# New instruction orders for TensorE, ScalarE, VectorE and SyncE in a two-layer kernel with gathered experts

## What was changed

The text of four plans is new; no function, tile, transfer or wait changes. Calls of the same stage keep their order. In the plan of TensorE, the `up` calls of batch 1 move from behind `add:0.5` to behind `add:0.2`; batch 1's last eighteen `max0` and its `nm0` stand ahead of `add:0.20` (before, `nm0:1.0` stood ahead of `add:0.22`). Batch 0's `max1:0.5`, `quant:0.0` and `sc1:0.0` to `sc1:0.3` stand ahead of `max0:2.3`, where they stood behind `max0:2.31`; twenty-four `max0` of batch 2 lie between `add:0.30` and `add:0.31`, twenty-four of batch 3 between `add:0.45` and `add:0.46`. `sc0:3.0` moves from ahead of `add:0.51` to ahead of `add:0.48`. At the end, `qkv1:3.0`, `qkv1:3.1`, `flip1:2.0` and `max1:3.0` move ahead of `add:0.62`, and `max1:3.1`, `proj1:2.0` and `nm1:3.0` ahead of `add:0.63`. ScalarE and VectorE get orders to match. SyncE issues `x:3.0` behind `stack0:1.0` in place of ahead of `store0:1.0`.

```diff
 PE_PLAN = """
...
-    down:0.1 keep:0.0 sim:0.1 add:0.0 add:0.1 max0:0.0 max0:0.1 max0:0.2 max0:0.3 max0:0.4 max0:0.5 add:0.2 max0:0.6 max0:0.7
-    max0:0.8 add:0.3 max0:0.9 max0:0.10 max0:0.11 max0:0.12 max0:0.13 max0:0.14 max0:0.15 max0:0.16 add:0.4 max0:0.17 max0:0.18
-    max0:0.19 max0:0.20 max0:0.21 norm0:1.1 add:0.5 up:1.4 up:1.5 up:1.6 up:1.7 add:0.6 max0:0.22 max0:0.23 max0:0.24 max0:0.25
...
-    norm0:2.1 add:0.14 proj0:0.0 up:2.4 up:2.5 up:2.6 up:2.7 add:0.15 down:2.1 max0:1.0 add:0.16 max0:1.1 max0:1.2 max0:1.3
-    max0:1.4 max0:1.5 add:0.17 max0:1.6 max0:1.7 max0:1.8 max0:1.9 max0:1.10 add:0.18 max0:1.11 max0:1.12 max0:1.13 max0:1.14
-    max0:1.15 max0:1.16 max0:1.17 max0:1.18 add:0.19 max0:1.19 max0:1.20 max0:1.21 max0:1.22 max0:1.23 max0:1.24 max0:1.25
-    max0:1.26 add:0.20 sim:2.0 max0:1.27 max0:1.28 max0:1.29 max0:1.30 max0:1.31 keep:2.0 norm1:0.0 qkv1:0.0 add:0.21 qkv1:0.1
...
-    up:3.7 add:0.29 max1:0.3 max1:0.4 down:3.1 max0:2.0 max0:2.1 max0:2.2 max0:2.3 add:0.30 max0:2.4 max0:2.5 max0:2.6 max0:2.7
-    max0:2.8 add:0.31 max0:2.9 max0:2.10 max0:2.11 max0:2.12 max0:2.13 max0:2.14 max0:2.15 max0:2.16 max0:2.17 max0:2.18
-    max0:2.19 max0:2.20 max0:2.21 max0:2.22 max0:2.23 max0:2.24 max0:2.25 add:0.32 add:0.33 max0:2.26 max0:2.27 max0:2.28
-    max0:2.29 max0:2.30 add:0.34 max0:2.31 sim:3.0 max1:0.5 quant:0.0 keep:3.0 nm0:2.0 add:0.35 sc1:0.0 sc1:0.1 nm1:0.1 pv1:0.0
...
-    add:0.43 qkv1:1.2 flip1:0.0 ctx0:2.0 max1:1.0 proj1:0.0 max1:1.1 flip0:2.0 add:0.44 proj0:2.0 max1:1.2 max0:3.0 max0:3.1
-    max0:3.2 add:0.45 max0:3.3 max0:3.4 max0:3.5 max0:3.6 max0:3.7 add:0.46 max0:3.8 max0:3.9 max0:3.10 max0:3.11 max0:3.12
-    max0:3.13 max0:3.14 max0:3.15 max0:3.16 max0:3.17 max0:3.18 max0:3.19 max0:3.20 max0:3.21 max0:3.22 max0:3.23 add:0.47
-    max0:3.24 max0:3.25 max0:3.26 max0:3.27 max0:3.28 max0:3.29 max0:3.30 max0:3.31 nm1:1.0 turnq:1.0 max1:1.3 add:0.48 add:0.49
-    max1:1.4 add:0.50 nm0:3.0 max1:1.5 quant:1.0 sc0:3.0 sc0:3.1 sc0:3.2 add:0.51 sc0:3.3 sc0:3.4 pv0:3.0 sc0:3.5 sc0:3.6
...
-    pv1:2.1 quant:2.0 nm1:2.1 ctx1:2.0 add:0.61 sc1:2.2 sc1:2.3 sc1:2.4 pv1:2.2 sc1:2.5 pv1:2.3 norm1:3.0 pv1:2.4 add:0.62
-    pv1:2.5 qkv1:3.0 qkv1:3.1 ctx1:2.1 add:0.63 max1:3.0 max1:3.1 flip1:2.0 proj1:2.0 nm1:3.0 norm1:3.1 qkv1:3.2 qkv1:3.3
...
+    down:0.1 keep:0.0 sim:0.1 add:0.0 add:0.1 max0:0.0 max0:0.1 max0:0.2 add:0.2 norm0:1.1 max0:0.3 max0:0.4 max0:0.5 up:1.4
+    up:1.5 up:1.6 up:1.7 add:0.3 max0:0.6 max0:0.7 max0:0.8 max0:0.9 max0:0.10 add:0.4 down:1.1 max0:0.11 max0:0.12 max0:0.13
+    max0:0.14 add:0.5 sim:1.0 max0:0.15 max0:0.16 max0:0.17 max0:0.18 max0:0.19 max0:0.20 max0:0.21 max0:0.22 add:0.6 max0:0.23
+    max0:0.24 max0:0.25 max0:0.26 max0:0.27 max0:0.28 max0:0.29 add:0.7 max0:0.30 max0:0.31 keep:1.0 sim:1.1 add:0.8 nm0:0.0
...
+    add:0.15 flip0:0.0 proj0:0.0 norm0:2.1 up:2.4 up:2.5 up:2.6 up:2.7 max0:1.0 max0:1.1 max0:1.2 add:0.16 max0:1.3 add:0.17
+    max0:1.4 down:2.1 max0:1.5 max0:1.6 max0:1.7 max0:1.8 add:0.18 max0:1.9 max0:1.10 max0:1.11 max0:1.12 max0:1.13 add:0.19
+    max0:1.14 max0:1.15 max0:1.16 max0:1.17 max0:1.18 max0:1.19 max0:1.20 max0:1.21 max0:1.22 max0:1.23 max0:1.24 max0:1.25
+    max0:1.26 max0:1.27 max0:1.28 max0:1.29 max0:1.30 max0:1.31 keep:2.0 norm1:0.0 sim:2.0 sim:2.1 qkv1:0.0 nm0:1.0 add:0.20
...
+    pv0:1.15 max1:0.2 add:0.26 ctx0:1.0 qkv0:2.0 flip0:1.0 add:0.27 nm1:0.0 turnq:0.0 max1:0.3 proj0:1.0 max1:0.4 add:0.28
+    max1:0.5 quant:0.0 sc1:0.0 sc1:0.1 nm1:0.1 add:0.29 pv1:0.0 pv1:0.1 sc1:0.2 sc1:0.3 max0:2.0 max0:2.1 max0:2.2 pv1:0.2
+    add:0.30 max0:2.3 max0:2.4 max0:2.5 max0:2.6 max0:2.7 pv1:0.3 max0:2.8 max0:2.9 max0:2.10 max0:2.11 max0:2.12 max0:2.13
+    max0:2.14 max0:2.15 max0:2.16 max0:2.17 max0:2.18 max0:2.19 max0:2.20 max0:2.21 max0:2.22 max0:2.23 max0:2.24 max0:2.25
+    max0:2.26 add:0.31 norm0:3.1 up:3.4 up:3.5 up:3.6 up:3.7 add:0.32 add:0.33 max0:2.27 max0:2.28 max0:2.29 max0:2.30 add:0.34
...
+    add:0.42 qkv1:1.2 sim:3.1 flip1:0.0 max1:1.0 ctx0:2.0 proj1:0.0 add:0.43 flip0:2.0 max1:1.1 proj0:2.0 max1:1.2 add:0.44
+    nm1:1.0 max0:3.0 max0:3.1 max0:3.2 max0:3.3 max0:3.4 max0:3.5 max0:3.6 max0:3.7 add:0.45 max0:3.8 max0:3.9 max0:3.10
+    max0:3.11 max0:3.12 max0:3.13 max0:3.14 max0:3.15 max0:3.16 max0:3.17 max0:3.18 max0:3.19 max0:3.20 max0:3.21 max0:3.22
+    max0:3.23 max0:3.24 max0:3.25 max0:3.26 max0:3.27 max0:3.28 max0:3.29 max0:3.30 max0:3.31 turnq:1.0 max1:1.3 max1:1.4
+    nm0:3.0 add:0.46 add:0.47 sc0:3.0 sc0:3.1 sc0:3.2 pv0:3.0 add:0.48 sc0:3.3 sc0:3.4 sc0:3.5 sc0:3.6 sc0:3.7 pv0:3.1 sc0:3.8
...
+    max1:2.1 flip1:1.0 max1:2.2 nm1:2.0 max1:2.3 add:0.57 proj1:1.0 max1:2.4 max1:2.5 sc1:2.0 add:0.58 pv1:2.0 sc1:2.1 pv1:2.1
+    nm1:2.1 add:0.59 sc1:2.2 turnq:2.0 sc1:2.3 add:0.60 pv1:2.2 quant:2.0 sc1:2.4 pv1:2.3 sc1:2.5 ctx1:2.0 pv1:2.4 pv1:2.5
+    add:0.61 norm1:3.0 ctx1:2.1 qkv1:3.0 qkv1:3.1 flip1:2.0 max1:3.0 add:0.62 max1:3.1 proj1:2.0 nm1:3.0 add:0.63 sc1:3.0
...
 DVE_PLAN = """
...
-    hs:3.5 hs:3.6 zs:0.30 acc:0.30 hs:3.7 max1:0.6 max1:0.7 max1:0.8 max1:0.9 dots:0.31 max0:2.0 max0:2.1 max0:2.2 max0:2.3
-    zs:0.31 acc:0.31 max0:2.4 max0:2.5 max0:2.6 max0:2.7 max0:2.8 dots:0.32 max0:2.9 max0:2.10 zs:0.32 max0:2.11 acc:0.32
-    max0:2.12 max0:2.13 max0:2.14 max0:2.15 max0:2.16 max0:2.17 dots:0.33 max0:2.18 max0:2.19 zs:0.33 max0:2.20 acc:0.33 mix:1.1
-    max0:2.21 max0:2.22 max0:2.23 res0:1.1 max0:2.24 dots:0.34 max0:2.25 zs:0.34 acc:0.34 max0:2.26 max0:2.27 max0:2.28
...
+    max1:0.11 acc:0.29 nm1:0.0 out1:0.0 lift1:0.1 dots:0.30 zs:0.30 acc:0.30 max0:2.0 max0:2.1 max0:2.2 dots:0.31 max0:2.3
+    max0:2.4 max0:2.5 max0:2.6 max0:2.7 max0:2.8 max0:2.9 max0:2.10 max0:2.11 max0:2.12 max0:2.13 max0:2.14 max0:2.15 max0:2.16
+    max0:2.17 max0:2.18 max0:2.19 max0:2.20 zs:0.31 max0:2.21 dots:0.32 acc:0.31 norm0:3.1 zs:0.32 max0:2.22 dots:0.33 acc:0.32
+    max0:2.23 zs:0.33 max0:2.24 max0:2.25 acc:0.33 max0:2.26 mix:1.1 dots:0.34 res0:1.1 hs:3.4 zs:0.34 norm1:1.0 hs:3.5 hs:3.6
+    acc:0.34 dots:0.35 hs:3.7 max0:2.27 max0:2.28 zs:0.35 max0:2.29 max0:2.30 acc:0.35 max0:2.31 dots:0.36 nm0:2.0 zs:0.36
...
 SP_PLAN = """
-    x:0.0 weights:0.0 weights:0.1 weights:0.2 weights:0.3 ones:0.0 res:0.0 x:1.0 store0:0.0 stack0:0.0 x:2.0 x:3.0 store0:1.0
-    stack0:1.0 res:1.0 store0:2.0 stack0:2.0 res:2.0 store0:3.0 stack0:3.0 out:0.0 res:3.0 out:1.0 out:2.0 out:3.0 out:3.1
+    x:0.0 weights:0.0 weights:0.1 weights:0.2 weights:0.3 ones:0.0 res:0.0 x:1.0 store0:0.0 stack0:0.0 x:2.0 store0:1.0
+    stack0:1.0 x:3.0 res:1.0 store0:2.0 stack0:2.0 res:2.0 store0:3.0 stack0:3.0 out:0.0 res:3.0 out:1.0 out:2.0 out:3.0 out:3.1
 """
```

More of the change, by code:

```diff
@@ L84 @@
[L84 to L87, removed]
@@ L93 @@
[L93 to L96, removed]
@@ L113 @@
[L113 to L116, removed]
@@ new lines @@
+    max0:0.24 max0:0.25 max0:0.26 max0:0.27 max0:0.28 max0:0.29 add:0.7 max0:0.30 max0:0.31 keep:1.0 sim:1.1 add:0.8 nm0:0.0
+    sc0:0.0 sc0:0.1 sc0:0.2 sc0:0.3 sc0:0.4 add:0.9 pv0:0.0 pv0:0.1 sc0:0.5 sc0:0.6 sc0:0.7 sc0:0.8 add:0.10 pv0:0.2 pv0:0.3
+    sc0:0.9 sc0:0.10 sc0:0.11 sc0:0.12 sc0:0.13 pv0:0.4 sc0:0.14 pv0:0.5 sc0:0.15 sc0:0.16 sc0:0.17 pv0:0.6 sc0:0.18 add:0.11
+    pv0:0.7 pv0:0.8 sc0:0.19 sc0:0.20 sc0:0.21 sc0:0.22 add:0.12 pv0:0.9 pv0:0.10 sc0:0.23 sc0:0.24 sc0:0.25 sc0:0.26 sc0:0.27
@@ new lines @@
+    pv0:0.11 sc0:0.28 pv0:0.12 sc0:0.29 sc0:0.30 add:0.13 pv0:0.13 pv0:0.14 sc0:0.31 pv0:0.15 qkv0:1.0 ctx0:0.0 add:0.14
+    add:0.15 flip0:0.0 proj0:0.0 norm0:2.1 up:2.4 up:2.5 up:2.6 up:2.7 max0:1.0 max0:1.1 max0:1.2 add:0.16 max0:1.3 add:0.17
+    max0:1.4 down:2.1 max0:1.5 max0:1.6 max0:1.7 max0:1.8 add:0.18 max0:1.9 max0:1.10 max0:1.11 max0:1.12 max0:1.13 add:0.19
+    max0:1.14 max0:1.15 max0:1.16 max0:1.17 max0:1.18 max0:1.19 max0:1.20 max0:1.21 max0:1.22 max0:1.23 max0:1.24 max0:1.25
+    max0:1.26 max0:1.27 max0:1.28 max0:1.29 max0:1.30 max0:1.31 keep:2.0 norm1:0.0 sim:2.0 sim:2.1 qkv1:0.0 nm0:1.0 add:0.20
@@ new lines @@
+    qkv1:0.1 qkv1:0.2 sc0:1.0 sc0:1.1 sc0:1.2 sc0:1.3 add:0.21 sc0:1.4 pv0:1.0 sc0:1.5 pv0:1.1 sc0:1.6 sc0:1.7 sc0:1.8 sc0:1.9
+    pv0:1.2 sc0:1.10 add:0.22 pv0:1.3 pv0:1.4 sc0:1.11 sc0:1.12 sc0:1.13 sc0:1.14 sc0:1.15 pv0:1.5 sc0:1.16 pv0:1.6 sc0:1.17
+    sc0:1.18 add:0.23 pv0:1.7 pv0:1.8 sc0:1.19 sc0:1.20 sc0:1.21 sc0:1.22 add:0.24 pv0:1.9 pv0:1.10 sc0:1.23 sc0:1.24 sc0:1.25
+    sc0:1.26 sc0:1.27 pv0:1.11 sc0:1.28 pv0:1.12 sc0:1.29 sc0:1.30 add:0.25 pv0:1.13 pv0:1.14 sc0:1.31 max1:0.0 max1:0.1
@@ new lines @@
+    max0:2.31 down:3.1 add:0.35 sim:3.0 nm0:2.0 keep:3.0 ctx1:0.0 add:0.36 sc1:0.4 sc1:0.5 sc0:2.0 sc0:2.1 sc0:2.2 pv1:0.4
+    sc0:2.3 sc0:2.4 pv1:0.5 sc0:2.5 pv0:2.0 sc0:2.6 add:0.37 pv0:2.1 pv0:2.2 sc0:2.7 sc0:2.8 sc0:2.9 sc0:2.10 sc0:2.11 pv0:2.3
+    sc0:2.12 pv0:2.4 sc0:2.13 sc0:2.14 add:0.38 pv0:2.5 pv0:2.6 sc0:2.15 sc0:2.16 sc0:2.17 sc0:2.18 add:0.39 pv0:2.7 pv0:2.8
+    sc0:2.19 sc0:2.20 sc0:2.21 sc0:2.22 sc0:2.23 pv0:2.9 sc0:2.24 pv0:2.10 sc0:2.25 sc0:2.26 sc0:2.27 pv0:2.11 sc0:2.28 add:0.40
```

(41 more changed lines are left out.)

108 lines of the change are left out of this document (53 added, 55 removed).

## The program it belongs to

```python
# x: (4, 256, 256) float32; four independent sequences ("batches")
xn = layernorm(x)
s = attention0(xn)       # 32 heads of width 8, 8 key/value groups, softmax over 256 keys
g = silu(experts0(xn))   # below
x = x + s * g
xn = layernorm(x)
s = attention1(xn)       # 16 heads of width 16, 4 groups, causal, with slopes times distance
g = silu(int8_linear(xn))
x = x + s * g

# experts0: h = W_down silu(W_up xn); two similarity tables of 45 keys per head give 8 and 8 best,
# then the best 8 of 64 pairs, for each of 8 heads; indices (4, 256, 8, 8) into 2048 rows
z = silu(sum(h * down_embed[indices]) * softmax(scores))
out = sum(z * up_embed[indices])
```

## The kernel as it stood

| what | before |
|---|---|
| time, median of 3 runs | 937.0 us (931.98 to 939.07) |
| the profiled execution: its own time, and its span | 931.74 us, 929.9 us |
| TensorE matmul busy | 583.0 us (63%) |
| VectorE busy | 553.5 us (60%) |
| ScalarE busy | 284.5 us (31%) |
| GpSimd busy | 511.4 us (55%) |
| indirect DMAs: busy, idle before them | 500.7 us, 341.8 us |
| software DMA queue: packets, MB, share of 16 engines | 32768, 100.70, 39.0% |
| hardware DMA queue of SyncE: packets, MB, share | 12790, 16.66, 6.6% |
| mean granted TensorE clock, share of full speed | 0.787 |

### Profiler output for the unedited kernel

One profiled execution on the slowest core, in us unless ns is written; L12 is line 12 of the kernel. 1 busy time (PEld: TensorE's weight loads), 2 busy tenths in 40 slices (PEclk: granted clock), 3 DMA queues, 4 the chain that ended last, 5 costly groups with the idle time before them and its releaser, 6 DMA issues.

```text
span 929.9 us, 10174 instructions
## 1 busy us (share of the span) xinstructions
PE 583.0 (63%) x2669; PEld 344.7 (37%) x2679; DVE 553.5 (60%) x2610; ACT 284.5 (31%) x776; POOL 511.4 (55%) x523
## 2 busy tenths in 40 slices
...
GB/s 244 114 97 212 137 144 87 132 138 133 124 167 173 128 136 111 134 123 177 171 129 94 123 129 104 124 131 204 126 131 147 120 144 104 119 100 130 18 13 12
DMA packets 46013, 118.20 MB, mean 127 GB/s; under 512 B 10688, under 2 KB 19520, under 8 KB 45667
## 3 DMA queue, kind: packets, MB, share of 16 engines
q0 software_dynamic: 32768, 100.70, 39.0%
q1 hardware_dynamic: 12790, 16.66, 6.6%
q10 hardware_dynamic: 396, 0.20, 0.1%
...
## 4 chain that ended last, share of the span: by engine, by line
DVE 28%; PE 27%; another core or an unknown queue 24%; issue 11%; ACT 6%; DMA 2%; SPq 1%; ACTq 0%; DVEq 0%
PE experts L918 7%; DVE nmax L1328 6%; DVE hot L1291 5%; PE outs L852 4%; DVE acc L1320 3%; PE turn L833 3%; PE outs L863 2%; ACT diag L1140 2%; PE turn L652 2%; PE turn L817 2%; DVE topi L1209 2%; ACT probs L1096 2%; DVE nwide L1337 1%; PE turn L786 1%
## 5 line engine op out<-in xcount | busy, mean ns | idle before, releaser
L611 POOL DMA_INDIRECT rows<-experts_table,idx x512 | 500.7, 978 | 341.8 <-issue 150.4
L918 PE MATMUL experts<-rows,diag 128*128 128x256 f32 x576 | 177.4, 465 | 83.5 <-ACT diag L1140 74.0
L918 PEld LDWEIGHTS experts<-rows,diag 128*128 128x128 f32 x576 | 130.7, 235 | 126.9 <-ACT diag L1140 83.2
L1096 ACT ACTIVATE probs<-turn 128x512 f32<-128x512 f32 x176 | 95.9, 595 | 108.4 <-remote 52.5
L1291 DVE CUSTOM_DVE_ANT_0 hot<-rows,h 128x128 f32<-128x128 f32 x512 | 115.3, 286 | 11.2 <-issue 6.4
L1140 ACT ACTIVATE diag<-ident,zs 128x128 f32<-128x128 f32 x288 | 91.1, 396 | 97.4 <-DVE zs L1304 72.7
L1328 DVE TENSOR_REDUCE nmax<-turn 128x2 f32<-128x512 f32 x128 | 81.9, 684 | 47.5 <-remote 35.4
L765 PE MATMUL turn<-stackk,stackq 125*128 125x256 bf16 x256 | 48.4, 313 | 72.1 <-DVE nmax L1328 33.2
L1320 DVE SCALAR_TENSOR_TENSOR acc<-rows,zs,acc 128x256 f32<-128x256 f32 x208 | 88.0, 479 | 6.2 <-DVE acc L1320 2.1
L852 PE MATMUL outs<-probs,v 128*32 128x512 f32 x256 | 67.3, 666 | 27.4 <-ACT probs L1096 24.7
L817 PE MATMUL turn<-stackq,stackk 128*128 128x512 bf16 x118 | 39.3, 427 | 51.0 <-issue 22.1
...
## 6 DMA issues: line engine op xcount, KB each, us to landing
rows<-experts_table,idx POOLq DMA_INDIRECT x512
...
```

The source lines that it names most:

```text
L611: nc.gpsimd.indirect_dma_start(rows[:, slot, c, :], None, tab, bass.IndirectOffsetOnAxis(ap=idx[:, b % 2, t, at:at + 1], axis=0),).then_in ...
L918: ins = mm(experts[:, s // FH, :], diag[:, g % 2, k - ON_DVE[b], :], rows[:, half_at(g, k // HALF)[0], k % HALF, PRIV:ROW], start=(s % FH ...
L1096: fn(probs[:, at % PROBS, :], ps[:, :], ACT.Exp).then_inc(exp_done[layer], 1)
```

## On the chip

The edit cost 1.4% of the run time.

The changed kernel took 959.47 us, the median of 10 runs (944.53 to 969.92), against 938.03 us (931.98 to 948.36, 10 runs) of the kernel before. The ratio of the two kernels is 1.0145, with a 95% interval of 1.0079 to 1.0211: slower by about 14 us. It leaves out the changed kernel's slow runs (six of the ten, and the profiled execution, all at 958.92 us or more), and so is smaller than the ratio of the medians. The prediction was 924 us.

What follows compares the result with a forecast made beforehand. The prediction took the stream of gathers, held up by the engines that free its ring, as the bound. From 937 us it took 10 us less waiting and 3 us at the end: 924 us, range 905 to 946 us.

Steps and rivals of the forecast that it cites:

- The stream of gathers sets the pace and is held by the engines that free its ring.: Gathers from 28.0 to 860.0 us set the pace; waits for free halves: 93.2 us for `add`, 37.0 us for `acc`.
- The 42.2 us called remote: Part of the gathers' waiting for free halves, listed beside 93.2 us for `add` and 37.0 us for `acc`.
- About 636 us of the 832 are a floor that no order changes.: Gather stream: 512 gathers at a median of 949 ns are 486 us, short gaps between them 150.4 us.
- The 21.20 us at 504 us are a wait for rows.: After gathers stopped 14 us at 491 us and two `add` groups ran, the engines stood 21.20 us waiting for rows.
- The new order keeps the engines on `max0` while rows are late anyway, and gives 10 us.: Over three batches, about 10 us less waiting of 130.2 us for `add` and `acc`.
- 3 us less at the end.: In the 70 us after the last gather, moving some batch 2 and 3 calls ahead of the last two `add` saves 3 us.
- the 69.41 us that the prediction sets beside them: At the end of the kernel, TensorE is busy 69.41 of 80 us at a clock near full.
- The strongest other side: runs of 24 `max0` hold `add` back, 955 us.: Gathers stop 5 to 8 us more in each of batches 1, 2, 3; about 955 us; slower by over 1%: 0.19.

## Review

### Why the prediction of 924 us was wrong

**The cause of the outcome.** The changed kernel is slower (959.47 against 938.03 us by the medians, 1.45% by the ratio) because calls that free the ring fall into stretches in which results reach the other engines late, and the new orders lose more there than the old. Such stretches come with long unbroken runs of gathers on GpSimd. In the clearest one of the changed kernel, 31 gathers ran without a pause from 529.9 to 568.9 us, and VectorE took up at 570.5 us what TensorE had done, by the profile, at 544.7 us. In between VectorE did nothing for 26 us and TensorE's granted clock fell from 1.00 to 0.50. That the long runs are needed for the loss was shown by taking only them away: with one wait of GpSimd for landed rows behind each group of eight gathers, the old orders took 900.4 us (from 939.93) and the new ones 898.89 us. The difference between the orders was gone and so were nearly all stops of GpSimd for `add` and `acc`: 130.2 us of waiting became 5.8 us with the old orders, 176.0 us became 5.3 us with the new. Which calls lose the time is read from the traces only. The largest piece is in batch 1, where eighteen `max0` now stand ahead of `add` for group 20 (eight before): GpSimd stopped there, ahead of groups 20 and 24, for 13.6 and 10.8 us, against 4.4 and 2.3 us before.

Step by step:

- *The stream of gathers sets the pace and is held by the engines that free its ring.* Right. The last gather came 35.3 us later: 45.8 us more waiting for `add` and `acc`, less some microseconds in other gaps and in the gathers themselves. The 42.2 us called remote, counted among the waits for free halves, are waits for `add` as well: TensorE's semaphore ended each of them.
- *About 636 us of the 832 are a floor that no order changes.* Right as a count, but it hid the point. That the gathers run close behind each other was taken to cost nothing elsewhere. With 172.7 us of pauses put between them the kernel became 40 us faster.
- *The 21.20 us at 504 us are a wait for rows.* This is the step that failed. The page had it under "another core or an unknown queue". The rows of the group in question had landed at 484.4 us, and the ScalarE instruction at the end of the wait reads four matmuls recorded at 504.77 us, whose semaphore came at 525.31 us. ScalarE was waiting for TensorE's results, held up while gathers ran. The Trainium skill, "Perfetto Trace Analysis", in "Summary: the profiler window per engine type", says that TensorE's recorded span goes to an estimated end, and that the actual end and the travel of the semaphore are hidden from the profile. The trace agrees, and here what is hidden is up to 26 us (matmuls recorded as ended at 544.7 us, their reader started at 570.5 us).
- *The new order keeps the engines on `max0` while rows are late anyway, and gives 10 us.* It fell with the step before. There was no slack of that kind to fill: rows were in place 1.6 to 2.9 us after their last gather in 61 of 64 groups. `max0` is itself a hand-over from TensorE to VectorE, and comes late in the same stretches (VectorE waited 9.33 us for one at 327.76 us). Instead of 10 us less, 45.8 us more were waited for `add` and `acc` in the profiled executions.
- *3 us less at the end.* Right in size: 65.7 us from the last gather to the end, 69.9 before. (Of these 70 us TensorE was busy 61; the 69.41 us that the prediction sets beside them are of 80.)
- *The strongest other side: runs of 24 `max0` hold `add` back, 955 us.* Close in the time (959.47), and half right in the mechanism. With the pause behind each group, the same runs of `max0` make `add` 7.6 to 13.6 us later than the old orders do, but GpSimd waits for TensorE only 5.0 us in all, so by themselves they cost nothing. With the new orders from group 28 on alone, which contain both runs of 24, the kernel took 949.37 us, 1.0057 [1.0014, 1.01] of the kernel before; with the new ones up to group 26 alone, which contain the run of eighteen in batch 1, four runs took 938.77 to 961.48 us. In the traces the changed kernel is 29.5 us behind at the end of `add` for group 26 already (440.6 against 411.1 us), before either run of 24, and 32 us for the last. What no run shows is how much the lengthened runs add where hand-overs are late.

What stays open: which calls of the new order land in the late stretches by their place, and which by chance. Four runs of the mixed kernel with the new first half go from 938.77 to 961.48 us, and the old orders with a pause behind every second group gave 918 and 950 us from the same program. That small shifts in time decide whether a stretch is bad would fit this, but was not shown. Nor was it tried by which path gathers delay the results. The semaphores could come late, or the matmuls themselves. The pause also keeps the number of gathers under way low, and that was not separated from the pause in issuing. And all times here go with recorded executions, so the runs don't show whether the delay is as long where nothing is recorded.
